# Differential attention: heads in pairs, written-out batches, q and k products in two halves

## The reference, cut to the stage that changes

Four blocks follow one another: differential attention, a mixture of experts, cross attention and a feed-forward block. Only the first is touched. All is float32; x is 4 x 512 x 256.

## Time and profile before

| What | Before |
| --- | --- |
| time, median of three | 1569.67 us |
| profiled execution: its own time / its span | 1577.03 / 1575.2 us |
| busy over the span: PE, DVE, ACT, POOL | 83%, 70%, 56%, 23% |
| first mask operation of the stage (DVE) | 35.73 us |
| last addition of the stage's output (DVE) | 673.51 us, lasting 0.69 us |
| copy of the value bank (ACT) | 64 times, 587 ns each |
| gathering products and their weight loads (PE, PEld) | 66.5 and 67.4 us |

### The profile page before, as it was taken

How to read it: one execution, slowest core, us unless ns; L and a number is a source line. 1 busy time by engine, 2 the same in 40 slices (tenths; PEclk the granted TensorE clock), 3 DMA queues, 4 the chain that set the end, 5 groups by cost and what they waited for, 6 DMA issues and landing times. The chain is left out here.

```text
span 1575.2 us, 21509 instructions
## 1 busy us (share of the span) xinstructions
PE 1305.4 (83%) x6316; PEld 735.5 (47%) x6330; DVE 1104.3 (70%) x2517; ACT 885.6 (56%) x1909; POOL 359.9 (23%) x230
## 2 busy tenths in 40 slices
PE   3788889868988888768999947989899999999551
PEld 1354445434554454454999922345225423632331
DVE  3999999969998999453222247654886688477676
ACT  2899889869998999523121104632563256245321
POOL 2211300221012000003000045810770175047200
PEclk8989979979899899769999979999999999999776
DMA  7766844555347434085555541110011002001100
GB/s 213 187 192 190 219 125 146 157 153 148 121 142 197 144 134 134 1 268 201 196 184 168 178 130 51 27 28 14 0 28 28 27 0 54 0 14 27 28 13 14
DMA packets 105902, 168.60 MB, mean 107 GB/s; under 512 B 8896, under 2 KB 63248, under 8 KB 104400
## 3 DMA queue, kind: packets, MB, share of 16 engines
q1 hardware_dynamic: 100512, 159.74, 34.1%
q0 software_dynamic: 1984, 4.72, 1.0%
q10 hardware_dynamic: 3312, 3.02, 0.5%
HBM read 131.79 MB, written 10.49 MB: 90 GB/s over the span
## 5 line engine op out<-in xcount | busy, mean ns | idle before, releaser
L455 ACT ACTIVATE a_prob<-a_prob,a_neg_max 128x512 f32<-128x512 f32 x512 | 370.8, 738 | 15.5 <-DVE a_neg_max L567 15.0
L567 DVE CUSTOM_DVE_ANT_0 a_prob<-a_bank,a_mask 128x512 f32<-128x512 f32 x512 | 333.6, 680 | 4.9 <-PE a_bank L350 4.9
L350 PE MATMUL a_bank<-a_k_packed,a_q_packed 96*128 96x512 bf16 x512 | 183.1, 404 | 70.7 <-DVE a_neg_max L567 49.3
L585 DVE SCALAR_TENSOR_TENSOR a_attn<-a_prob,a_coef 128x512 f32<-128x512 f32 x256 | 209.6, 819 | 29.7 <-PE a_bank L350 17.5
L1675 ACT ACTIVATE c_prob<-c_prob 128x1024 f32<-128x1024 f32 x128 | 135.0, 1056 | 121.0 <-DVE c_prob L1801 120.3
L359 PE MATMUL a_bank<-ident,a_attn 128*128 128x128 f32 x1024 | 172.9, 295 | 26.2 <-ACT a_attnT L463 25.4
L1801 DVE TENSOR_SCALAR c_prob<-c_scores 128x1024 f32<-128x1024 f32 x128 | 153.5, 1212 | 54.3 <-PE c_scores L1406 52.9
L359 PEld LDWEIGHTS a_bank<-ident,a_attn 128*128 128x128 f32 x1024 | 128.3, 151 | 128.7 <-ACT a_attnT L463 60.4
L463 ACT COPY a_attnT<-a_bank 128x512 f32<-128x512 f32 x256 | 151.7, 594 | 8.3 <-PE a_bank L359 4.3
L1358 POOL TENSOR_TENSOR c_key_sum<-c_key_sum,c_prob 128x1024 f32<-128x1024 f32 x64 | 152.0, 2375 | 8.8 <-POOL c_key_sum L1358 4.1
L1406 PE MATMUL c_scores<-c_qT,kT 64*128 64x512 f32 x512 | 136.5, 644 | 18.7 <-DVE c_prob L1801 13.4
(11 more groups left out here) (265 smaller groups left out, 1868.9 us busy)
## 6 DMA issues: line engine op xcount, KB each, us to landing
a_mask<-in_mask_Bx16xSxS_ff_dram SPq DMA_DIRECT2D x64, 1024.0 KB, 5.6
b_w<-in_L_ffn_W_dram SPq DMA_DIRECT2D x24, 1024.0 KB, 4.8
a_k_packed<-a_part SPq DMA_DIRECT2D x96, 128.0 KB, 4.7
a_q_packed<-a_part SPq DMA_DIRECT2D x96, 128.0 KB, 5.4
b_w_all<-in_L_ffn_W_dram SPq DMA_DIRECT2D x8, 1024.0 KB, 12.0
c_recip_b<-c_recip_d SPq DMA_DIRECT2D x16, 512.0 KB, 5.6
x_sorted<-zeros SPq DMA_DIRECT2D x24, 128.0 KB, 5.6
b_x_slots<-x_sorted SPq DMA_DIRECT2D x24, 128.0 KB, 2.9
```

Source lines behind the costliest of these rows:

```text
L350: pe.matmul(score_ps[n % 4][:, :], q_packed[:, hm, q * P:(q + 1) * P], k_packed[:, hm, :], start=True, stop=True).then_inc(S["scores"], 1)
L455: act.activation(tile, tile, ACT.Exp, bias=neg_max[:, h % 2, q, m:m + 1], scale=-1.0, accum_out=row_sum[:, h % 2, m, q:q + 1]).then_inc(S[ ...
L567: dve.tensor_tensor_reduce(prob[:, h % 2, q, m, :], score_ps[(u * MAPS + m) % 4][:, :], mask[:, h % 2, q, :], -1.0, 3.0e38, ALU.add, ALU.m ...
L585: dve.scalar_tensor_tensor(out=attn[:, h % 2, q, :], in0=prob[:, h % 2, q, 1, :], scalar=coef[:, h % 2, q:q + 1], in1=prob[:, h % 2, q, 0, ...
```

```diff
+        v = sb("v", [P, TOK_TILES, HEADS // 2, 3, DH])
...
+        PLAN = [(1, "qk", 6, 0), (5, "qk", 7, 0), (12, "v", 0, 0), (14, "v", 1, 0),
+                (21, "turn_o", 0, -1), (23, "turn_o", 1, -1), (25, "out", 0, -1), (28, "out", 1, -1),
+                (31, "in", 0, 1), (33, "in", 1, 1), (35, "in", 2, 1), (37, "in", 3, 1), (39, "qk", 0, 1), (43, "qk", 1, 1),
+                (47, "qk", 2, 1), (51, "qk", 3, 1), (55, "qk", 4, 1), (59, "qk", 5, 1)]
+        START = [("in", 0), ("in", 1), ("in", 2), ("in", 3), ("qk", 0), ("qk", 1)]
+        FIRST_PLAN = [(1, "qk", 2, 0), (5, "qk", 3, 0), (8, "qk", 4, 0), (12, "v", 0, 0), (14, "v", 1, 0),
+                      (17, "qk", 5, 0), (21, "qk", 6, 0), (25, "qk", 7, 0)] + [p for p in PLAN if p[3] > 0]
+        TAIL_BANKS = {("turn_o", 0): job_ps, ("turn_o", 1): score_ps[0], ("out", 0): score_ps[1], ("out", 1): score_ps[2]}
...
+        def planned(u, first, last, delay=0, half=1):
+            return [p[1:] for p in plan(first, last) if p[0] + delay + (half if p[1] == "qk" else 0) == u]
...
-            with eng.Fori(1, BATCH - 1) as b:
+            for b in range(1, BATCH):
                 for u in range(UNITS):
-                    body(b, u, False, False, False)
-            for u in range(UNITS):
-                body(BATCH - 1, u, False, True, False)
+                    body(b, u, False, b == BATCH - 1, False)
...
+                sp.wait_ge(S["w_in"], 32)
                 load_mask(0, 0)
...
-                    if not (isinstance(b, int) and b == 0 and w == 0):
-                        pe.wait_ge(S["gathered"], b * HEADS + w // TOK_TILES)
+                    if h % 2 == 0 and not (isinstance(b, int) and b == 0 and w == 0):
+                        pe.wait_ge(S["gathered"], b * BLOCKS + w // (2 * TOK_TILES))
                     for k in range(TOK_TILES):
-                        mm = pe.matmul(value_ps[32 * k:32 * (k + 1), :], v[:, k, h * DH:h * DH + 32], attnT[:, place(h, k), :], start=True, stop=True)
+                        mm = pe.matmul(value_ps[32 * k:32 * (k + 1), :], v[:, k, h // 2, h % 2:h % 2 + 2, :].rearrange("p s d -> p (s d)"),
+                                       attnT[:, place(h, k), :], start=h % 2 == 0, stop=h % 2 == 1)
...
+                        mm = pe.matmul(value_ps[:, q * 2 * DH:(q + 1) * 2 * DH], value_part[:, q * P:(q + 1) * P], gather_cols[:, :], start=True, stop=True)
...
                     for kind, i, o in planned(u, first, last) if not tail else []:
+                        if kind == "qk":
+                            product(kind, i, b + o, parts=(1,))
+                    for kind, i, o in planned(u, first, last, half=0) if not tail else []:
...
-                        product(kind, i, b + o)
+                        product(kind, i, b + o, parts=(0,) if kind == "qk" else range(DK))
...
+                def third_part(c, i):     # VectorE, for the first two products alone
+                    dve.wait_ge(S["rest_ready"], c * 8 + i + 1)
+                    dve.tensor_copy(part[:, i % 2, 1, :], rest[:, :]).then_inc(S["part2"], 1)
+                    dve.wait_ge(S["part2"], c * 8 + i + 1)
+                    dve.tensor_tensor(part[:, i % 2, 2, :], rest[:, :], part[:, i % 2, 1, :], ALU.subtract).then_inc(S["part3"], 1)
...
+                        if tail and out:
+                            last_head = out[0]
+                            dve.wait_ge(S["gathered"], c * BLOCKS + last_head // 2 + 1)
+                            squares_of(slice(0 if at < 2 * TOK_TILES else last_head - 1, last_head + 1), c, last_head == HEADS - 1)
```

More of the change, by code:

```diff
@@ L204, in one, with by_maps @@
             return bass.ds(b, 1)
+        def by_maps(j):
+            return ((wk, wq)[j][:, :, :].rearrange("p k (f d s) -> p (k f) d s", d=DH, s=MAPS_PER_TILE),
+                    raw_w[:, j].rearrange("p k (f s d) -> p (k f) d s", d=DH, s=MAPS_PER_TILE))
         with nc.Block() as block:
@@ L296, in _, with product @@
             def _(pe):
-                def product(kind, i, c, bank=job_ps):
+                def product(kind, i, c, bank=job_ps, parts=range(DK)):
                     if kind == "in":
@@ L308, in product @@
                         w, src, f = (wq, xnT, i // 2) if i % 2 else (wk, ctxT, i // 2)
-                        for k in range(DK):
+                        for k in parts:
                             mm = pe.matmul(bank[:, :], w[:, k, f * P:(f + 1) * P], src[:, k, :],
                                            start=k == 0, stop=k == DK - 1)
-                        mm.then_inc(S["qk_mm"], 1)
+                        if DK - 1 in parts:
+                            mm.then_inc(S["qk_mm"], 1)
                     elif kind == "v":
@@ L388, in body @@
                         turn(b, *s)
-                    if (s := stage(u, TURN_OUT, first, tail)) and s[1] == 0:
+                    if (s := stage(u, TURN_OUT, first, tail)) and s[1] == 0 and s[0] % 2:
                         turn_out(b, s[2])
                     for kind, i, o in planned(u, first, last) if not tail else []:
+                        if kind == "qk":
+                            product(kind, i, b + o, parts=(1,))
+                    for kind, i, o in planned(u, first, last, half=0) if not tail else []:
                         order = [p[1:] for p in plan(first, last)]
@@ L403, in body @@
                                     pe.wait_ge(*released("v", 1, b))
-                                else:
-                                    pe.wait_ge(*released(*{("turn_o", 1): ("turn_o", 0), ("out", 0): ("turn_o", 1), ("out", 1): ("out", 0)}[kind, i], b))
+                                    pe.wait_ge(S["masked"], BATCH * UNITS * MAPS)
                                 if (kind, i) == ("out", 0):
                                     pe.wait_ge(S["oT_ready"], b * 2 + 2)
-                                product(kind, i, b)
+                                product(kind, i, b, TAIL_BANKS[kind, i])
                 pe.wait_ge(S["rest_in"], 48)
@@ L476, in body @@
                         exps(b, u)
-                    if (s := stage(u, COPY_VALUES, first, tail)) and s[1] == 0:
+                    if (s := stage(u, COPY_VALUES, first, tail)) and s[1] == 0 and s[0] % 2:
                         copy_values(b, s[2])
@@ L545, in _ @@
                     s = dve.tensor_reduce(small[:, 0, i * HEADS:(i + 1) * HEADS], lam_in[:, 2 * i, :].rearrange("p (h d) -> p h d", d=DH), AX.X, ALU.add)
-                s.then_inc(S["dve_setup"], 1)
-                dve.tensor_scalar(rms_col[:, 1:2], rms_col[:, 0:1], 1.0 - LAMBDA_INIT, None, ALU.mult).then_inc(S["dve_setup"], 1)
+                s.then_inc(S["lam_ready"], 1)
+                dve.tensor_scalar(rms_col[:, 1:2], rms_col[:, 0:1], 1.0 - LAMBDA_INIT, None, ALU.mult).then_inc(S["lam_ready"], 1)
+                for n, (kind, i) in enumerate(START):
+                    if kind == "qk":
+                        split(i, 0, START_BANKS[n])
+                        third_part(0, i)
+                dve.wait_ge(S["rest_in"], 48)
+                statistics(range(TOK_TILES, ALL_TILES))
                 invert_deviation(slice(TOK_TILES, ALL_TILES), 2)
@@ L618, in body @@
                     sums = sums if sums and sums[1] == 0 else None
-                    out = out if out and out[1] == 0 else None
+                    out = out if out and out[1] == 0 and out[0] % 2 else None
                     if sums:
@@ L639, in body @@
                         at = u - UNITS if tail else u
-                        if at == OUT_SQUARES:
+                        if tail and out:
+                            last_head = out[0]
+                            dve.wait_ge(S["gathered"], c * BLOCKS + last_head // 2 + 1)
+                            squares_of(slice(0 if at < 2 * TOK_TILES else last_head - 1, last_head + 1), c, last_head == HEADS - 1)
+                        if at == OUT_SQUARES and not tail:
                             squares(c)
@@ L645, in body @@
                             if kind == "out" and at == when + 1:
-                                add_out(i, c)
+                                add_out(i, c, TAIL_BANKS[kind, i] if tail else job_ps)
                     if not tail:
@@ L657, in _ @@
                     body(0, u, True, False, False)
-                with dve.Fori(1, BATCH - 1) as b:
-                    own.loop(b, DVE_A, 1)
+                for b in range(1, BATCH):
                     for u in range(UNITS):
[L661 to L664, removed]
+                        body(b, u, False, b == BATCH - 1, False)
                 for u in range(UNITS, UNITS + TAIL):
@@ L1212, in cross_attention_and_ffn, with hq @@
         tap_rows, tap_raw = spread[0:HID_TILES, :, :], undo[0:HID_TILES, 0:3 * P]
-        def hq(f):
-            return act_h[:, f // 2, :].bitcast(BF16)[:, (f % 2) * SEQ:(f % 2 + 1) * SEQ]
+        def hq(f, source=None):
```

(135 more changed lines are left out.)

131 lines of the change are left out of this document (65 added, 66 removed).

## The result

The changed kernel took 1524.68 us in the median of four runs (1523.31 to 1528.26), beside 1573.83 us for the kernel before: a ratio of 0.9687, with a 95% interval of 0.9624 to 0.9749. That is 49 us less, inside the predicted range and near its likeliest 1532 us. The profiled execution took 1528.26 us, its span 1526.4 us.

What follows compares the result with a forecast made beforehand. VectorE and ScalarE were taken as nearly tied limits of the first stage's steady part. Gains of 13 + 8 + 3 + 9 + 5 = 38 us gave about 1532 us, range 1512 to 1553.

Steps and rivals of the forecast that it cites:

- the change acts on the first stage only: Whole kernel: the change touches only the differential attention, which ends at about 674 us of the span.
- The loop's return: Return of the loop over batches, 300 to 360 us: some 16 us lost, 13 us counted back with written-out batches.
- The wait for DMAs to take the parts of q and k away: First stage: products four units apart remove most of ScalarE's waits and much of VectorE's first-part wait; 8 us counted.
- Pairs of heads: First stage: halving 64 value bank copies takes about 19 us off ScalarE, but only 3 us show.
- The drain: First stage's tail: pairs, separate banks and squares by pairs shorten VectorE's waits for turned values and first output product; 9 us.
- The start: Start of the first stage: W_q copied on VectorE and the thirds there too give about 5 us.
- The way to end slower: Batches: longer written-out code arrives late; three 16 us stops replace one, costing 32 us more, ending near 1577 us.

## Why the prediction came out right, and what it missed

The time fell by 49 us, from 1573.83 to 1524.68 us, where 38 us were forecast, in a range from 1512 to 1553 us. Four sources of some size are shown, each by taking it back alone. The end of the last block is the largest: with the old last block the kernel took 1543.52 us, and the stretch from the last clip to the end went from 96.7 back to 113.0 us. The loop over batches comes next: with it put back, 1539.87 us, of which 10.5 us stand in the two batches. With the products for q and k whole again, three units apart and at their old units, it took 1536.47 us, and with the value bank copied for every head again 1529.91 us. By the medians the four losses are 18.8, 15.2, 11.8 and 5.2 us, 51.0 in all. That this is about the whole gain is in part chance: the profile with the loop put back has 4.9 us more in a block whose code is the same (796.5 us in place of 791.6). By the stretches where each part acts the losses are 16.3 us at the end, 10.5 for the loop, 12.3 in batches 0 to 2 for the plan and 5.9 for the heads in the batches and the drain, 45.0 in all, of 53.3 us that the first stage (36.7) and the end (16.6) gave together. What the start and the rest of the drain gave, 2.3 and 6.6 us, was not taken back by any run.

- **The step that failed: "the change acts on the first stage only."** It does not. The rewritten end of the last block gave 16.6 us of the profile's 48.8, and the sum had no term for it. The stage itself came out near its forecast: 38 us were counted and 36.7 came (2.3 at the start, 25.2 in the batches, 9.2 in the drain). In part that is luck, for the loop and the start were counted 2.5 and 2.7 us too high and the wait for the q and k parts about 4 us too low. The total was too small by about what the missing term gave, less 4.4 us lost between; the measured time lies in the range because the range was wide enough for a term of that size.
- **The loop's return, counted at 13 us: right in kind, a little large.** It costs 10.5 us, all at one place, where VectorE waits 10.5 us for scores while TensorE's sequencer has nothing to wait for that the profile shows. The Trainium skill, page Advanced Engine Details and Errata, section Control Flow Timing, gives about 51 ns for a branch and 108 ns with a compare. The trace has about a hundred times the larger of them for this return, so the branch itself is not what costs. What the trace shows beside it are loads of instructions: 9 packets on the instruction queues in the 18 us around the return, where the kernel without the loop has 2. That the engines wait for these loads fits, and no run here proves it.
- **The wait for DMAs to take the parts of q and k away, counted at 8 us in all: too small, in another place, and only in part that wait.** The old plan costs 9.4 us in batch 0 and 2.9 us in batches 1 and 2 together, 12.3 us. The prediction looked for it in the later batches too, where with the old plan ScalarE waits 8.5 us for these DMAs (6.8 for q, 1.7 for k) and VectorE only 2.4 us for the first part behind them. In batch 0 ScalarE waits 8.3 us for them, and VectorE 3.1 us for the first part; the rest of the 9.4 us are waits for scores and exponentials whose cause stays open. The prediction also counted on much of VectorE's wait for the first part, 23.7 us before. Of it 14.8 us lie ahead of the first mask operation, where no plan of the batches acts, and 8.9 us were there to win.
- **Pairs of heads, counted at 3 us in the steady part: right.** Without them the four batches are 3.3 us longer although ScalarE makes 32 copies more of 586 ns, 18.8 us of work, partly in time in which it had waited for VectorE (32.9 us with pairs, 24.0 without). They give 2.6 us more in the drain.
- **The drain, counted at 9 us: right** (9.2 us). Of it 2.6 us belong to the pairs by the run; that the rest comes from the separate banks and the squares taken early is read from the trace and was not tried alone.
- **The start, counted at 5 us: too much.** The first mask operation came 2.3 us earlier. VectorE made the first two remainders 1.8 and 3.4 us earlier (at 19.75 and 22.10 us in place of 21.53 and 25.53), but TensorE then waited 10.8 us for the packed q parts to land, where it had waited 9.7 us. The new start was not taken back alone.
- **The way to end slower, written-out code that arrives late, did not happen**: batches 1 and 2 took 148.3 and 148.7 us, and no wait of VectorE for scores in the stage exceeds 2.8 us.

What remains open: the four runs were not made in pairs, so that the parts add up says nothing of how they act together. Batches 1 and 2 won 20.4 us, while the runs that took one part back lost 10.5, 2.9 and 3.1 us there, 16.5 in all.

## What to carry to other kernels

Read a diff to its last line before summing: the largest single term of this one stood in its second half, in a block that its title does not name. A gain on an engine that is nearly tied with another is worth only what the other lets through (18.8 us of ScalarE's work, 3.3 us of time), while a stop of all engines is worth its full length. At the end of a kernel, look for work that can be done before the last input comes: TensorE had stood idle for 15.94 us until all reciprocals were there, and now makes half of the output product ahead of them. The trip through memory that a product replaced was the smaller part, about 3.4 us of the 11.3 us won up to the second sum by VectorE's waits; no run took these two apart.

## What the runs showed of the hardware

The experts' router became slower without a change in its code: from the block's first statistic to the slots it took 40.0 us before and 43.5 us after. The granted clock tells it, first in the kernel before, then in the one after:

```profile
687.00:693.00 6.00, 6.00 (x46) 6.00 (x46) 3.44 (x14) 1.85 (x4) 0.00 (x0) 0.78 1.04 322
693.00:701.00 8.00, 8.00 (x39) 7.86 (x38) 0.29 (x2) 1.17 (x2) 0.00 (x0) 0.50 1.09 350
```

```profile
650.00:658.00 8.00, 8.00 (x41) 8.00 (x39) 3.78 (x15) 2.16 (x5) 0.00 (x0) 0.50 0.95 330
658.00:667.00 9.00, 9.00 (x44) 9.00 (x43) 0.00 (x0) 1.17 (x2) 0.00 (x0) 0.50 1.09 348
```

Before, the clock rose from the lower of its two levels (1.2 GHz) for part of the router's products and fell back; after, they ran at the lower level throughout, though TensorE was busy all the time. From the experts' first statistic to the first of the cross attention it was 250.2 us before, and 254.4 to 255.2 us in the changed kernel and all four experiments. The four experiments agree with the changed kernel: 0.50 over these products, and 43.5 us to the slots. Why the clock did not rise was not tried.

The rest of the unchanged code, to the last clip, varied by more: its whole stretch lay between 785.7 and 796.5 us in the five kernels after. A single pair of profiles therefore can't place a gain of less than 10 us by the total; cut at the same instructions, those parts of the stage whose code is the same agree within 1 or 2 us.
